# A bidirectional Mamba layer with a quantized FFN: the second pair of two groups a step takes its B product from TensorE and its C product from GpSimd

## What was changed

In the second and fourth group of a step, in chunks 1 to 5 (80 of the 128 steps), the second pair is done as the first: ScalarE writes its decays into `hb` and not into PSUM, TensorE writes its delta u B into PSUM banks 2 and 3 (`times_b_second`, from a second set of diagonal tiles of B that replaces the broadcast B in `Bsl`), and the scan reads both. GpSimd no longer computes delta u B for these pairs nor adds their carry, and multiplies both pairs by C (`times_c`, then `times_c_second`); VectorE skips its C product there. Where a state is carried to the next chunk, ScalarE saves the last column in two copies instead of one, since the first pair can be multiplied before the second is scanned. The order of GpSimd's work, and the loads and stores of the diagonal tiles, follow from that.

```diff
+PE_GROUPS = (1, 3)
+PE_CHUNKS = range(1, 6)
+
+
+def whole(G):
+    s, g = divmod(G, NG)
+    return 0 <= s < NSTEP and g in PE_GROUPS and s // NET in PE_CHUNKS
...
                                        rhs=acar_sl(s)[:, a0:a0 + 1], start=False, stop=True)
                 mm.then_inc(b_product, 1)
 
+            def times_b_second(G):
+                if not whole(G):
+                    return
+                s, g = divmod(G, NG)
+                j, et = divmod(s, NET)
+                q = j * NG + g
+                cr = carried(s)
+                if et == 0:
+                    pe.wait_ge(ld_B[q % 5], 16 * (q // 5 + 1))
+                pe.wait_ge(scanned, 2 * G)
+                for k in range(4):
+                    for n in range(2):
+                        i = 2 * k + n
+                        mm = pe.matmul(out=ps[:, (2 + n) * TC + k * P:(2 + n) * TC + (k + 1) * P],
+                                       lhsT=ring(duT, s, 2)[:, k * P:(k + 1) * P],
+                                       rhs=bcast_sl(j, g)[:, i * P:(i + 1) * P],
+                                       start=(k == 0), stop=(k == 3 and not cr))
+                if cr:
+                    for n in range(2):
+                        t0 = (2 + n) * TC + first(s)
+                        a0 = GN * g + 2 + n
+                        mm = pe.matmul(out=ps[:, t0:t0 + 1], lhsT=ident[:],
+                                       rhs=acar_sl(s)[:, a0:a0 + 1], start=False, stop=True)
+                mm.then_inc(b_second, 1)
+
             def turn_du(s, j):
                 pe.wait_ge(du_done, s + 1)
                 take(pe, MU, ("duT", s))
...
                         pe.wait_ge(gated, s)
                     pe.matmul(out=bank(YB), lhsT=diagd[:, (s % 2) * P:(s % 2 + 1) * P],
                               rhs=ring(uring, s, UR), start=True, stop=False).then_inc(dskipped, 1)
-                pe.wait_ge(pc_done, G + 1)
-                pe.wait_ge(c_done, G + 1)
+                pe.wait_ge(pc_done, pc_no(G))
+                pe.wait_ge(c_done, split_no(G))
                 for n in range(GN):
                     mm = pe.matmul(out=bank(YB), lhsT=ident[:], rhs=ring(hb_sl(G), n, GN),
                                    start=False, stop=(g == NG - 1 and n == GN - 1))
...
                     delta_in(s + 2)
                 if more:
                     turn_du(s + 1, None)
+                times_b_second(G0 + 1)
                 times_b(G0 + 2)
                 total(s, "1")
                 units(s, 1)
...
                 total(s, "2")
                 if more:
                     project("z", s + 1, MU)
+                times_b_second(G0 + 3)
                 sum_states(G0 + 1)
                 for a, bk in zip(us, (MC, MB)):
                     convolve(a, bk)
...
                 if g == 0 and p_ == 0:
                     act.wait_ge(delta_done, s + 1)
                     act.wait_ge(far_set, s + 1)
-                if p_ == 0 and G >= 4:
+                in_hb = p_ == 0 or whole(G)
+                if in_hb and G >= 4:
                     act.wait_ge(y_summed, G - 3)
-                if p_ == 1 and G >= 1:
+                elif in_hb:
+                    pass
+                elif p_ == 1 and G >= 1:
                     act.wait_ge(scanned, 2 * G)
                 elif p_ == 1:
                     act.wait_ge(free[2], uses[2])
                     act.wait_ge(free[3], uses[3])
                 for n in (2 * p_, 2 * p_ + 1):
                     col = half * 256 + et * NS + g * GN + n
-                    act.activation(out=bank(n) if p_ else ring(hb_sl(G), n, GN),
+                    act.activation(out=ring(hb_sl(G), n, GN) if in_hb else bank(n),
                                    in_=ring(delta, s, 3), func=AF.Exp,
                                    scale=A_sb[:, col:col + 1]) \
-                        .then_inc(exp_ps if p_ else exp_hb, 1)
+                        .then_inc(exp_hb if in_hb else exp_ps, 1)
 
             def keep_carry(G):
                 if G >= 0 and carry_out(G // NG):
+                    n0 = 2 if whole(G) else 0
                     act.wait_ge(scanned, 2 * G + 2)
-                    act.activation(out=h_keep(G), in_=h_last(G), func=AF.Copy).then_inc(carry_a, 1)
+                    act.activation(out=h_keep(G, n0, GN), in_=h_last(G, n0, GN), func=AF.Copy) \
+                        .then_inc(carry_a, 1)
+
+            def keep_first(G):
+                if whole(G) and carry_out(G // NG):
+                    act.wait_ge(scanned, 2 * G + 1)
+                    act.activation(out=h_keep(G, 0, 2), in_=h_last(G, 0, 2), func=AF.Copy) \
+                        .then_inc(carry_a, 1)
 
             def evac(s, slot):
                 for unit in plan.evac[s, slot]:
...
                         put_x(i)
                 decay(G0 + 2, 0)
                 keep_carry(G0)
-                decay(G0 + 1, 1)
+                if not whole(G0 + 1):
+                    decay(G0 + 1, 1)
                 evac(s, "1")
                 if s + 2 < NSTEP:
                     delta_exp(s + 2)
                 if more:
                     put_du(s + 1, None)
+                keep_first(G0 + 1)
                 sweep(s, "1")
                 decay(G0 + 3, 0)
+                if whole(G0 + 3):
+                    decay(G0 + 3, 1)
                 keep_carry(G0 + 1)
                 decay(G0 + 2, 1)
                 evac(s, "1b")
...
                 sweep(s, "2")
                 decay(G0 + 4, 0)
                 keep_carry(G0 + 2)
-                decay(G0 + 3, 1)
+                if not whole(G0 + 3):
+                    decay(G0 + 3, 1)
                 evac(s, "2")
                 if jd is not None and jd < 2 * NCH - 1:
                     put_dbc(jd)
+                keep_first(G0 + 3)
                 sweep(s, "3")
                 decay(G0 + 5, 0)
+                if whole(G0 + 5):
+                    decay(G0 + 5, 1)
                 sweep(s, "3b")
 
 
...
                 if not info(s)[2]:
                     h, a = h[:, ::-1], a[:, ::-1]
                 if p_ == 0:
-                    dve.wait_ge(exp_hb, 2 * G + 2)
+                    dve.wait_ge(exp_hb, 2 * (G + 1 + whole_no(G - 1)))
                     dve.wait_ge(b_product, G + 1)
                     d0, d1 = h, a
                 else:
-                    dve.wait_ge(exp_ps, 2 * G + 2)
-                    if carried(s):
-                        dve.wait_ge(carry_added, carry_no(G))
+                    if whole(G):
+                        dve.wait_ge(exp_hb, 2 * (G + 1 + whole_no(G)))
+                        dve.wait_ge(b_second, whole_no(G))
+                        d0, d1 = h, a
                     else:
-                        dve.wait_ge(b_done, G + 1)
-                    d0, d1 = a, h
+                        dve.wait_ge(exp_ps, 2 * split_no(G))
+                        if carried(s):
+                            dve.wait_ge(carry_added, carry_no(G))
+                        else:
+                            dve.wait_ge(b_done, split_no(G))
+                        d0, d1 = a, h
                 dve.tensor_tensor_scan(out=h, data0=d0, data1=d1, initial=0.0, op0=ALU.mult,
                                        op1=ALU.add).then_inc(scanned, 1)
 
             def times_c(G):
                 s, g = divmod(G, NG)
                 q = s // NET * NG + g
+                if whole(G):
+                    return
                 if carry_out(s):
                     dve.wait_ge(carry_a, keep_no(G))
                 dve.wait_ge(scanned, 2 * G + 2)
...
 
             def times_b(G):
                 s, g = divmod(G, NG)
-                if s >= NSTEP:
+                if s >= NSTEP or whole(G):
                     return
                 j = s // NET
                 q = j * NG + g
...
                 q = s // NET * NG + g
                 if G < 0:
                     return
-                pool.wait_ge(c_done, G + 1)
+                pool.wait_ge(c_done, split_no(G))
+                if whole(G):
+                    pool.wait_ge(scanned, 2 * G + 1)
                 if carry_out(s):
-                    pool.wait_ge(carry_a, keep_no(G))
+                    pool.wait_ge(carry_a, keep_no(G) - whole(G))
                 if s % NET == 0:
                     pool.wait_ge(ld_C[q % 5], 16 * (q // 5 + 1))
                 pool.tensor_mul(out=hb_half(G, 0), in0=hb_half(G, 0),
                                 in1=ring5(Csl, q)[:, 0:1024]).then_inc(pc_done, 1)
+
+            def times_c_second(G):
+                s, g = divmod(G, NG)
+                q = s // NET * NG + g
+                if g == 1 and s < NQ:
+                    pool.wait_ge(capped, s + 1)
+                if g == 3 and s + 2 < NSTEP:
+                    pool.wait_ge(du_done, s + 3)
+                pool.wait_ge(scanned, 2 * G + 2)
+                if carry_out(s):
+                    pool.wait_ge(carry_a, keep_no(G))
```

(121 more changed lines are left out.)

8 lines of the change are left out of this document (4 added, 4 removed).

## What the kernel has to compute

```python
def _mamba(x, win, wconv, bconv, wx, wdt, bdt, Alog, Dp, wout):
    u, z = jnp.split(x @ win.T, 2, axis=-1)
    ...                                     # causal convolution of 4 taps over u
    u = jax.nn.silu(conv(u) + bconv)
    dbc = u @ wx.T                          # dt (64 columns), B (16), C (16)
    delta = jax.nn.softplus(dt @ wdt.T + bdt)
    A = -jnp.exp(Alog)
    dA = jnp.exp(delta[..., None] * A)
    dBu = (delta * u)[..., None] * Bm[:, :, None, :]
    def step(h, t):
        dA_t, dBu_t, C_t = t
        h = dA_t * h + dBu_t                # 16 states for each of 2048 channels
        return (h, jnp.einsum('bdn,bn->bd', h, C_t))
    ...
    y = jnp.swapaxes(ys, 0, 1) + u * Dp
    return (y * jax.nn.silu(z)) @ wout.T

xn = _layernorm(x)
s = concat([mamba_forward(xn), flip(mamba_backward(flip(xn)))]) @ wproj.T + bproj
g = _silu(relu(xn @ ternary(W1).T + b1) @ ternary(W2).T + b2)   # FFN of 4096
x = x + s * g
```

## The kernel as it stood

| | us |
|---|---|
| median of 3 runs | 3097.75 (3072.08 to 3219.11) |
| the profiled execution | 3086.78 |
| its span, slowest core (all: 3047.8 to 3085.2) | 3085.2 |
| VectorE busy | 2816.6 (91%) |
| ScalarE busy | 2522.7 (82%) |
| TensorE busy (matmul) | 2473.1 (80%) |
| GpSimd busy | 2365.6 (77%) |

### One profiled run, no edit

One profiled execution on the slowest core, in us unless ns is written; L12 is line 12 of the kernel. 1 busy time (PEld: TensorE's weight loads), 2 busy tenths in 40 slices (PEclk: granted clock), 3 DMA queues, 4 the chain that ended last, 5 costly groups with the idle time before them and its releaser, 6 DMA issues.

```text
span 3085.2 us, 55175 instructions; the slowest of 8 cores (3047.8 to 3085.2 us)
## 1 busy us (share of the span) xinstructions
PE 2473.1 (80%) x14504; PEld 1188.9 (39%) x14504; DVE 2816.6 (91%) x2037; ACT 2522.7 (82%) x4343; POOL 2365.6 (77%) x1746
## 2 busy tenths in 40 slices
PE   5466887888876778788888888888888887888986
PEld 2233333433433333344434433444444343443443
DVE  4689998899889999999999999999999998999886
ACT  3579998999989999888978898889888876666562
POOL 2369886887768888788888877888888876777663
PEclk9788998999987888899999999999999998998788
DMA  9659878776675645722243223432252433745334
GB/s 196 168 124 212 188 161 178 153 166 169 186 163 144 163 136 143 189 86 94 89 131 103 87 91 88 134 101 89 88 136 90 134 104 96 209 128 162 109 120 133
DMA packets 358989, 419.73 MB, mean 136 GB/s; under 512 B 104992, under 2 KB 279456, under 8 KB 347168
## 3 DMA queue, kind: packets, MB, share of 16 engines
q1 hardware_dynamic: 334944, 380.90, 42.6%
q0 software_dynamic: 22736, 34.90, 7.9%
q10 hardware_dynamic: 1008, 0.40, 0.1%
HBM read 381.49 MB, written 77.91 MB: 149 GB/s over the span
## 4 chain that ended last, share of the span: by engine, by line
PE 39%; ACT 24%; issue 12%; DVE 9%; SPq 5%; POOL 5%; DMA 4%; ACTq 1%; DVEq 0%; POOLq 0%
PE ps L681 9%; PE ps L804 7%; ACT ps L1110 6%; DVE hb L1332 6%; PE ps L856 6%; ACT hb L1110 4%; PE ps L830 4%; PE ps L841 3%; POOL hb L1557 3%; PE ps L766 3%; PE ps L711 2%; DVE hb L1343 2%; ACT L1110 2%; POOL hb L1533 2%; DMA wp_scr<-ev 1%
## 5 line engine op out<-in xcount | busy, mean ns | idle before, releaser
L1557 POOL TENSOR_TENSOR hb<-hb,Csl 128x1024 bf16<-128x1024 bf16 x512 | 1086.5, 2122 | 459.1 <-DVE hb L1343 440.1
L1332 DVE TENSOR_TENSOR_SCAN hb<-hb,ps 128x1024 bf16<-128x1024 bf16 x512 | 1159.0, 2264 | 79.6 <-PE ps L774 57.5
L1332 DVE TENSOR_TENSOR_SCAN hb<-ps,hb 128x1024 bf16<-128x1024 f32 x512 | 1168.8, 2283 | 31.7 <-ACT ps L1110 29.7
L1533 POOL TENSOR_TENSOR hb<-du,Bsl 128x1024 bf16<-128x1024 bf16 x512 | 1087.6, 2124 | 65.3 <-PE ps L804 55.7
L1110 ACT ACTIVATE hb<-delta,A_sb 128x512 bf16<-128x512 bf16 x1024 | 681.0, 715 | 166.3 <-PE ps L804 164.3
L804 PE MATMUL ps<-hb,ident 128*128 128x512 bf16 x2048 | 566.8, 402 | 180.3 <-POOL hb L1557 176.2
L1110 ACT ACTIVATE ps<-delta,A_sb 128x512 f32<-128x512 bf16 x1024 | 659.7, 676 | 37.4 <-DVE hb L1332 37.1
L681 PE MATMUL ps<-xn,win 128*128 128x512 bf16 x1920 | 501.4, 409 | 40.9 <-ACT duT L1047 34.6
L766 PE MATMUL ps<-Bsl,duT 128*128 128x128 bf16 x4096 | 335.9, 229 | 129.8 <-DVE hb L1332 112.0
L1343 DVE TENSOR_TENSOR hb<-hb,Csl 128x1024 bf16<-128x1024 bf16 x512 | 354.1, 692 | 35.7 <-ACT hcar L1118 34.5
L804 PEld LDWEIGHTS ps<-hb,ident 128*128 128x128 bf16 x2048 | 194.0, 101 | 459.6 <-issue 290.0
(11 more groups left out here) (108 smaller groups left out, 2533.5 us busy)
## 6 DMA issues: line engine op xcount, KB each, us to landing
win<-winq SPq DMA_DIRECT2D x208, 256.0 KB, 2.7
arena<-w1t_sl SPq DMA_DIRECT2D x64, 512.0 KB, 7.0
slab<-w1q SPq DMA_DIRECT2D x32, 1024.0 KB, 5.6
arena<-w2t_sl SPq DMA_DIRECT2D x64, 512.0 KB, 5.3
slab<-w2q SPq DMA_DIRECT2D x32, 1024.0 KB, 5.6
slab<-wp_scr SPq DMA_DIRECT2D x24, 1024.0 KB, 5.2
Csl<-bc_scr SPq DMA_DIRECT2D x32, 512.0 KB, 7.8
y_scr<-yb SPq DMA_DIRECT2D x128, 128.0 KB, 1.8
```

The source lines that it names most:

```text
L1332: dve.tensor_tensor_scan(out=h, data0=d0, data1=d1, initial=0.0, op0=ALU.mult, op1=ALU.add).then_inc(scanned, 1)
L1533: pool.tensor_mul(out=hb_half(G, 1).rearrange("p (n t) -> p n t", n=2), in0=ring(du, s, 2).unsqueeze(1).broadcast_to([P, 2, TC]), in1=bcas ...
L1557: pool.tensor_mul(out=hb_half(G, 0), in0=hb_half(G, 0), in1=ring5(Csl, q)[:, 0:1024]).then_inc(pc_done, 1)
```

## Timing with the edit

Run time went up by 1.2%.

The changed kernel takes 3117.8 us (median of 7 runs) where the kernel before takes 3082.5 us (median of 7): a ratio of 1.012, with a 95% interval of 1.0091 to 1.0148. It is slower by about 35 us.

The account below looks back on a forecast made before the run. VectorE was taken to bound chunks 2 to 5. Gains of 12 to 14 us in chunks 4 and 5, 17 in chunk 3, 6 to 8 each in 1 and 2, about 56 us, took 3087 to 3032 us, range 2990 to 3080.

Parts of the forecast that it names:

- 12 to 17 were forecast: Gain left a chunk after TensorE's added work: 12 to 14 us in chunks 4 and 5, 17 us in chunk 3.
- VectorE bounds the kernel, so its C products are worth up to 22 us a chunk: Chunks 2 to 5: removing 160 C products of 678 ns from VectorE saves at most 108 us, 22 us a chunk.
- TensorE gets about 20 us more a chunk, and there is little room for its waits: Two more product sets a step, 0.61 us each; at the ceiling TensorE would be busy 321 of 328 us a chunk.
- ScalarE leaves 6 to 8 us of gain in chunks 1 and 2: ScalarE, busy 333 of 350 us, gets longer exponentials (679 to 716 ns) and more copies, leaving 6 to 8 us each.
- GpSimd's sum hardly moves, and it has idle time: GpSimd swaps two B products for two C products of 2122 ns; it idles 151 of 1050 us before its C products.
- The way to the other side that was named: TensorE waits for GpSimd's second C product, scans wait 2.1 us a step: 170 us lost, about 3150 us; over 2% slower 0.07.

## Afterwards

### Why the prediction was wrong

The prediction was 3032 us, 56 us faster; measured is 3117.8 us, 35 us slower than the 3082.5 us of before.

**The main cause, in two parts.** First, the work taken from VectorE set next to nothing of the time any more. With the second pair's C product put back on VectorE, and all the rest of the change left in, the kernel took 3116.5 us, the same as with the change within some 20 us, although VectorE then worked about 15 us more in a window of 350 us; chunks 1 to 5 took 1800 us in place of 1797. What sets the steps of the second half of chunk 4 now is a ring of ScalarE and TensorE, a loop of waits that closes once a step: ScalarE evacuates a unit's PSUM bank (copies its result out), TensorE then runs the next unit, the z projection, the second B product and the state sum, and the sum frees the buffer for ScalarE's next decays, which stand ahead of the next evacuation. The change lengthened this ring by two decays of 0.62 us and a B product of 0.45 us, so these steps went from 21.0 to 21.66 us instead of shorter. Moving only these two decays behind the evacuation gave 20.62 us a step, and 3085.0 us for the kernel in one run; with a carry copy moved as well it took 3092.0 us, 1.0028 of the kernel before. Second, the new diagonal tiles of B take four more stores to HBM a chunk, element by element, in SyncE's queue, which is already backed up at the starts of chunks 1 to 3, and the loads of the tiles wait in that queue until the stores have landed (35.0 us in five waits on core 4). The nine steps around these starts lost 26 us. With the added stores left out from chunk 2 on, and chunk 1's tiles read again, the starts of chunks 2 and 3 fell from 79.5 and 79.2 us to 68.5 and 72.2 us, and the ratio to the kernel before from 1.012 to 1.0047. With the decays moved and the stores left out the ratio was 0.9949, and chunks 3, 4 and 5 gained 7 to 9 us each, where 12 to 17 were forecast.

**Point by point.**

- "VectorE bounds the kernel, so its C products are worth up to 22 us a chunk": wrong in its conclusion. VectorE was busy 345 of 350 us, but the ring beside it was hardly shorter. With the ring shortened the steps of chunk 4 take 20.5 to 20.6 us against 20.9 to 21.0 before, while VectorE is busy only about 19.8 us of such a step. An engine busy 99% of the time says that it bounds; it doesn't say by how much. This was the step that failed. The 22 us, 108 us in all, were also too many: VectorE's busy time fell by 88 us (2816.6 to 2728.1). The sum took 678 ns a product, but where nothing waits the next instruction starts 601 ns after a C product does, so that a product removed saves less than its row shows.
- "TensorE gets about 20 us more a chunk, and there is little room for its waits": the size was right (20.5 us in the window of chunk 4), but the room was judged by sums. TensorE was busy 306 of 350 us, not 321 of 328. What counted was not its sum but that its B product and sum stand behind a unit which waits for ScalarE. That the second pair stands behind a unit and the z projection was seen, and priced at a loss of some of the gain; the ring through that place took all of it in these steps, though the B product is only 0.45 us of what was added and the two decays of ScalarE are the larger part: with them moved and the B product left there, the steps were shorter than before the change.
- "ScalarE leaves 6 to 8 us of gain in chunks 1 and 2": wrong for chunk 2, which lost 21 us (352 to 373), about 12 of them in its inner steps; chunk 1 lost 3.5 us (387.9 to 391.4). The longer decays and added copies were counted as sums; their places in ScalarE's order were not. By moving the two decays behind the evacuation a step inside chunk 2 fell from 22.51 to 21.65 us, near the 21.44 of before; moving the new decays only behind the next ones that ScalarE writes to PSUM, still ahead of the evacuation, gave 21.60 us there, so in chunk 2 these runs don't say which of the two places counts. Moving a carry copy as well, so that ScalarE didn't wait for the scan there, gave no more (21.64 us).
- "GpSimd's sum hardly moves, and it has idle time": right. Its products keep their 2122 ns, and with its second C products taken away the kernel took 3116.5 us, as with them.
- The way to the other side that was named, TensorE waiting for GpSimd's second C product and the scans for TensorE, gave about 3150 us; the kernel did become slower, but by another way: VectorE's waits were for ScalarE's PSUM decays, 124.5 us against 16.9 before.
- The added stores and loads of diagonal tiles were not in the sum at all. The steps around the starts of chunks 1 to 3, where they are issued, lost 26 us, most of the loss; 18 us of this came back at the starts of chunks 2 and 3 with the stores left out.

**What stays open.** The start of chunk 1 kept 90.5 us against 82.0 us with chunk 1's own added stores still in; that these are the cause there too is argued from chunks 2 and 3. No run separates the time that the stores take in the queue from the wait of the loads for their landing. What holds the steps of the first half of chunk 4 at 20.5 us, with the change as with both causes out, was not tested; with the C products back on VectorE they took 20.77 us, so there a part of the forecast gain did come. Chunk 7, in which no pair was moved, took 374.8 us against 371.3 before, and this wasn't traced. A layout with fewer or earlier stores was not tried.

### What to carry to other kernels

Before moving work off the busiest engine, find the second-longest loop, not the second-busiest engine: follow one turn from a buffer's release round to its next release through the engines' orders, and see whether the change puts instructions inside it. An instruction that is added costs by its place in an engine's order: two decays made a step 1.0 us longer ahead of an evacuation that TensorE waited for than behind it. And price the transfers that come with a new operand in the queue and at the moment where they are issued, above all where a stage begins.

### What the runs showed of the hardware

GpSimd's products can hold up VectorE's short operations. When the carry was saved in one copy, GpSimd's first C product ran beside two short operations of VectorE, delta times u and the clamp of an exponential, and these took 1257 and 1587 ns on average instead of 401 and 271; the scans beside them kept 2264 ns. The Trainium skill's page "SBUF — State Buffer" says in its terms that VectorE and GpSimd share a port pair that is locked for a whole instruction, so that the loser blocks; these numbers agree, with mean delays below the 2122 ns of one GpSimd product. Of the eleven products of delta and u in that window (core 4), ten started 1.0 to 1.3 us after a GpSimd product did and ended about 0.3 us after it; the one that started 0.2 us before the GpSimd product kept its 0.40 us. In the changed kernel GpSimd waits for these two operations before its second C product, and there they keep their 401 and 271 ns.

A store of one row onto a diagonal is dear out of proportion to its 1 KB. The page's count of packets in the kernel before, the changed one, and the one without the added stores from chunk 2 on:

```profile
DMA packets 358989, 419.73 MB, mean 136 GB/s; under 512 B 104992, under 2 KB 279456, under 8 KB 347168
```

```profile
DMA packets 369610, 420.49 MB, mean 135 GB/s; under 512 B 115344, under 2 KB 289808, under 8 KB 357776
```

```profile
DMA packets 361354, 420.47 MB, mean 136 GB/s; under 512 B 107088, under 2 KB 281552, under 8 KB 349520
```

Twenty added stores make 10,352 more packets under 512 B, about 518 each, and the sixteen left out take 8,256 away. A store landed after 8.95 us in the chain at the start of chunk 3, and SyncE's next issues behind such stores took 2.7 to 4.4 us each there. The Trainium skill's page "DMA: Bandwidth & Descriptors", in its rules for kernel authors, says that a last dimension which isn't contiguous becomes one descriptor for each element; the trace agrees, at about one packet for each of the 512 elements.
